# Eight-core gated linear attention plus mixture-of-experts layer: the token table's matmuls move behind the third head's output, the decay chain ahead of them

## The chip, the cores and the metric

One Trainium2 chip, all 8 cores, each with its own sequence of 2048 tokens; the cores do not exchange data. The metric is device time in microseconds (us) of the slowest core. Five engines are named below as the profile names them: PE (TensorE), DVE (VectorE), ACT (ScalarE), POOL (GpSimd) and SP (SyncE, here only a DMA queue). Each runs its own instructions in the order written and waits on semaphores.

## What is computed

Per core, for its `x` of 2048x1024:

```python
q, k, v = x@Wq, x@Wk, x@Wv            # 4 heads, 256 / 256 / 512 columns
gk = log_sigmoid(x@Wgk + bgk) / 16    # one decay per token and head
gc = cumsum(gk)                       # decay sums; within a chunk
A  = (q k^T) * exp(gc_t - gc_s), masked to s <= t
o  = A v + (q * exp(gc)) S            # S: 256x512 state of each head
S  = exp(gt) S + (k * exp(gt - gc))^T v
x  = layernorm(x + (rms(o) * silu(x@Wg)) @ Wo)
# mixture of experts, 8 experts, top 2 of a softmax over 8 logits
x  = layernorm(x + sum_k gate_k * (gelu(x@w_in[e_k]) @ w_out[e_k]))
```

## The kernel before

The attention part works through 16 tiles of 128 tokens (`for t in range(NT)`, once in each engine's function). Iteration `t` does three things at once, in an order written out by hand for every engine:

- the four heads of tile `t`: `at_mm` (scores, L464, L465), `o_mm` (output, L485 to L487) and `s_mm` (state update, L494, L496) on PE; `mask` (L964), `og` (L970, the gated and scaled output) and `s_out` (L978, L980, the new state) on DVE; `rms` (Square, Ln and Exp, L777 to L781) on ACT;
- the projections of tile `n = t + 1`: `gk`, `v`, `q`, `k`, `g` on PE (chunks of eight 128x512 matmuls, L404; L387 and L388 for `gk`). The decays of tile `n` go through all engines: `gk(n)` on PE, `softplus(n)` on ACT (L714 to L718) and then on DVE (L898, L900, writes `gsp`), `gc(n)` on PE (sums along the tile, L392, L393), `cumdecay(n)` on DVE (L906, L908, writes `gcs`, raises `v_gs`), `decays(n)` on ACT (L727, L728), and `gcb(n)` on PE (the sums spread over a whole 128x512 bank, L398), on which `rowdecay`, `pairmin` and `pairdecay` go on;
- what is left of older tiles: `wo(t-1)`, the output projection in four blocks of eight matmuls (L511), `res`, `mean`, `var`, `norm` (L990 to L1010), and the routing. For routing, `rank(t-2)` counts on PE (L551, L552) and DVE, and ends in `pk` (L1061), the place of each token within its expert. POOL makes six 128x128 one-hot tables from it (L304 to L306, semaphore `g_oh`), `tok_mm(t-2)` on PE multiplies them (four matmuls of 128x128, L560) and `tok_add(t-2)` on DVE adds the result to the token table `TL` (L1065, semaphore `v_tk`).

Three of these results share one PSUM bank, `T0`: `GK` (columns 32 to 35), `GC` and `GTT` (36 to 43) and `TOK` (64 to 319), and `gcb` writes all 512 columns of it. So `gk(n)` waited until `tok_add` had read `TOK`. `tok_mm(t-2)` stands after the second head's output and before the last `wo` block.

After the 16 tiles comes the dispatch (which tokens go to which of 39 blocks), the expert stage over these blocks, and the combine with the second layernorm. Weight tables for the experts are converted by long DMAs during the first 515 us or so of the attention part.

Of the kernel before, what the change touches and what calls it, by code (L numbers as in the profile page):

```python
# [16 lines left out]
NT = 16  # L17
# [29 lines left out]
def build_nc():  # L47
# [32 lines left out]
    with contextlib.ExitStack() as ctx:  # L80
# [283 lines left out]
        def pe_engine(e):  # L364
# [13 lines left out]
            def gk(n):  # L378
                e.wait_ge(s["v_xt"], n + 1)
                if n == 1:  # L380
                    e.wait_ge(s["a_d"], 1)
                if n == 2:
                    e.wait_ge(s["a_oga"], 1)
                if n >= 3:
                    e.wait_ge(s["v_tk"], n - 2)
                for c in range(8):
                    e.matmul(GK, xfm[:, cs(c)], wgk[:, cs(c, 4)], start=(c == 0), stop=False)  # L387
                e.matmul(GK, onesr[:, :], bgkr[:, :], start=False, stop=True).then_inc(s["p_gk"], 1)  # L388
# [5 lines left out]

            def gcb(n):
                e.wait_ge(s["v_gs"], n + 1)
                for h in range(NHEAD):
                    i = e.matmul(T0f[:, cs(h)], gsp[:, h:h + 1].broadcast_to([128, 128]), utri[:, :],  # L398
                                 start=True, stop=True)
                i.then_inc(s["p_gcb"], 1)  # L400
# [55 lines left out]
            def at_mm(t, h):  # L456
                if h > 0:
                    e.wait_ge(s["v_at"], 4 * t + h)
                else:
                    e.wait_ge(s["a_qt"], t + 1)  # L460
                    e.wait_ge(s["a_kt"], t + 1)
                    if t > 0:
                        e.wait_ge(s["a_ogb"], t)
                e.matmul(T1f[:, 0:128], kT[:, cs(2 * h)], qT[:, cs(2 * h)], start=True, stop=False)  # L464
                e.matmul(T1f[:, 0:128], kT[:, cs(2 * h + 1)], qT[:, cs(2 * h + 1)], start=False,  # L465
                         stop=True).then_inc(s["p_at"], 1)
# [23 lines left out]
            def s_mm(t, h):  # L490
                e.wait_ge(s["v_kd"], t + 1)
                if h > 0:
                    e.wait_ge(s["v_s"], 4 * t + h)
                e.matmul(PB[:, 0:512], kd[:, h * 256:h * 256 + 128], v_[:, cs(h, 512)],  # L494
                         start=True, stop=True)
                e.matmul(PB[:, 512:1024], kd[:, h * 256 + 128:h * 256 + 256], v_[:, cs(h, 512)],  # L496
                         start=True, stop=True).then_inc(s["p_s"], 1)
# [57 lines left out]
            def tok_mm(r):  # L555
                e.wait_ge(s["g_oh"], r + 1)
                e.wait_ge(s["v_rk"], r + 1)
                for v_k, base in ((COLO, 0), (COHI, 128)):
                    for kk in range(2):
                        i = e.matmul(TOK[:, base:base + 128], v_k[kk], ROWH[kk],  # L560
                                     start=(kk == 0), stop=(kk == 1))
                i.then_inc(s["p_tk"], 1)
# [24 lines left out]
            for t in range(NT):  # L587
                n = t + 1
                if t > 0:
                    wo(t - 1, 0, 0)  # L590
                o_mm(t, 0)
                at_mm(t, 1)
                if t >= 2:
                    rank(t - 2)
                if t > 0:
                    wo(t - 1, 0, 1)
                s_mm(t, 0)
                if t > 0:
                    wo(t - 1, 1, 0)
                o_mm(t, 1)  # L600
                at_mm(t, 2)
                if t >= 2:
                    tok_mm(t - 2)
                if t > 0:
                    wo(t - 1, 1, 1)
                s_mm(t, 1)
                if n < NT:
                    gk(n)
                    v(n, 0)
                o_mm(t, 2)  # L610
                at_mm(t, 3)
                if n < NT:
                    gc(n)
                    v(n, 1)
                s_mm(t, 2)
                if n < NT:
                    gcb(n)
                    v(n, 2)
                o_mm(t, 3)
                if n < NT:  # L620
                    q(n, 0)
                s_mm(t, 3)
                if n < NT:
                    v(n, 3)
                    q(n, 1)
                oga(t)
                if n < NT:
                    k(n, 0)
                    k(n, 1)
                ogb(t)  # L630
                if n < NT:
                    qtr(n)
                    g(n, 0)
                    g(n, 1)
                    ktr(n)
                if t > 0:
                    xptr(t - 1)
                if n < NT:
                    g(n, 2)
                if t > 0:  # L640
                    logits(t - 1)
                if n < NT:
                    g(n, 3)
                if t + 2 < NT:
                    xt(t + 2)
                if n < NT:
                    at_mm(n, 0)
# [58 lines left out]
        def act_engine(e):  # L706
# [121 lines left out]
            for t in range(NT):  # L828
                n = t + 1
                rms(t, 0)  # L830
                rms(t, 1)
                if n < NT:
                    softplus(n)
                rms(t, 2)
                if n < NT:
                    decays(n)
                if t > 0:
                    sumsq(t - 1)
                if n < NT:
                    rowdecay(n)  # L840
                    pairdecay(n)
                rms(t, 3)
                if t > 0:
                    rstd(t - 1)
                if n < NT:
                    q_out(n, 0)
                    q_out(n, 1)
                og_feat_a(t)
                og_feat_b(t)
                if n < NT:  # L850
                    q_feat(n)
                    silu(n, 0)
                    silu(n, 1)
                    k_feat(n)
                    silu(n, 2)
                if t > 0:
                    lg_out(t - 1)
                if n < NT:
                    silu(n, 3)
                if t > 0:  # L860
                    gate_exp(t - 1)
# [24 lines left out]
        def dve_engine(e):  # L886
# [176 lines left out]
            def tok_add(r):  # L1063
                e.wait_ge(s["p_tk"], r + 1)
                e.tensor_tensor(TL[:, :], TL[:, :], TOK, ALU.add).then_inc(s["v_tk"], 1)  # L1065
# [96 lines left out]
            for t in range(NT):  # L1162
                n = t + 1
                mask(t, 0)
                mask(t, 1)
                if t >= 2:
                    rank(t - 2)
                    gates(t - 2)
                og(t, 0)
                if t > 0:  # L1170
                    res(t - 1, 0)
                s_out(t, 0)
                mask(t, 2)
                og(t, 1)
                if t >= 2:
                    tok_add(t - 2)
                if t > 0:
                    res(t - 1, 1)
                    mean(t - 1)
                s_out(t, 1)  # L1180
                if n < NT:
                    softplus(n)
                mask(t, 3)
                if n < NT:
                    v_out(n, 0)
                og(t, 2)
                if n < NT:
                    cumdecay(n)
                if n < NT:
                    v_out(n, 1)  # L1190
                s_out(t, 2)
                if n < NT:
                    pairmin(n)
                    v_out(n, 2)
                if t > 0:
                    var(t - 1)
                og(t, 3)
                s_out(t, 3)
                if n < NT:
                    v_out(n, 3)  # L1200
                if t > 0:
                    norm(t - 1)
                if n < NT:
                    pairmask(n)
                    k_out(n, 0)
                    k_out(n, 1)
                    k_decay(n)
                    q_decay(n)
                if t == 0:
                    e.wait_ge(s["c_wo"], 16)  # L1210
                    for cc in range(16):
                        i = e.tensor_scalar(W3[:, cs(cc, 1024)], W3[:, cs(cc, 1024)],  # L1212
                                            gnw4[:, cc % 4:cc % 4 + 1], None, ALU.mult, ALU.bypass)
                    i.then_inc(s["v_wo"], 1)
                if t > 0:
                    xp_feat(t - 1)
                    route(t - 1)
                if t + 2 < NT:
                    x_feat(t + 2)
# [138 lines left out]
```

## Time and profile before

| what | value |
|---|---|
| median of 3 runs | 1219.3 us (1218.22 to 1219.87) |
| profiled execution, its own time | 1213.31 us |
| its span on the slowest core (core 1) | 1211.8 us; the eight cores 1198.5 to 1211.8 us |
| PE busy | 954.3 us, 79% of the span |
| DVE, ACT, POOL busy | 577.2, 415.9, 251.8 us |
| attention tiles t = 2 to 14 | from 179 to 712 us |
| granted TensorE clock, mean of the eight cores | 0.908 to 0.912 |

A row of the profile reads: start in us, duration, engine, line of the kernel, operation, what is written from what is read, count; in square brackets how long the engine stood idle before it and what released it. "PA" to "PD" and "T" are PSUM tiles, "BIG" and "WORK" are the two large SBUF tensors that hold most buffers. The granted clock is a share of full speed: 1.00 is 2.4 GHz and 0.50 is 1.2 GHz.

### The profile page before, as it was taken

The page shows a single profiled execution, that of the slowest core. Times are in us where ns is not written, and L with a number is a line of the kernel's source. Part 1 is how long each engine was busy: PE and PEld are TensorE (multiplying, and loading weights), DVE is VectorE, ACT ScalarE, POOL GpSimd, SP SyncE. Part 2 cuts the span into 40 slices and gives each one's busy share as a digit, 9 for nine tenths or more (in the row PEclk, how much of TensorE's full clock was granted, in tenths as well). Part 3 has the DMA queues.
Part 4 walks back from the last instruction along what each step waited for, and adds up shares of the span by engine and source line. Part 5 has one row for each costly group of instructions (what it writes and reads, how often), then busy time and mean ns, then how long its engine had stood idle before and what let it go on. Part 6 is the DMA issues. An engine that isn't in the chain of part 4 may idle for free.

```text
span 1211.8 us, 18833 instructions; the slowest of 8 cores (1198.5 to 1211.8 us)
## 1 busy us (share of the span) xinstructions
PE 954.3 (79%) x5698; PEld 485.4 (40%) x5698; DVE 577.2 (48%) x1402; ACT 415.9 (34%) x833; POOL 251.8 (21%) x293
## 2 busy tenths in 40 slices
PE   2248999999999999999999973599869987996200
PEld 1013445445444544454445431355435543542000
DVE  2004655655564565556555654234324432332487
ACT  1003454445444544453445350122212221221243
POOL 9000010110011011101110112333223331331462
PEclk9769999999999999999999996799989998998655
DMA  9999999999999999810000094122692257239485
GB/s 150 169 170 165 139 113 116 116 128 122 107 125 120 122 110 124 120 29 28 1 28 27 27 328 156 56 70 64 203 368 67 66 173 244 71 68 331 131 263 178
DMA packets 48912, 157.30 MB, mean 130 GB/s; under 512 B 13936, under 2 KB 14192, under 8 KB 46256
## 3 DMA queue, kind: packets, MB, share of 16 engines
q0 software_dynamic: 34272, 110.43, 53.1%
q1 hardware_dynamic: 14544, 45.67, 11.4%
q8 instruction: 50, 0.82, 0.3%
q14 instruction: 46, 0.38, 0.1%
HBM read 342.98 MB, written 60.56 MB: 333 GB/s over the span
## 4 chain that ended last, share of the span: by engine, by line
PE 65%; DMA 9%; POOL 6%; issue 5%; DVE 5%; DVEq 4%; ACT 3%; another core or an unknown queue 3%; ACTq 0%; POOLq 0%; SPq 0%
PE PA L404 26%; PE PA L511 6%; PE PC L701 5%; PE PD L702 5%; DMA WORK<-xrow,WORK 5%; PE T L367 4%; DMA BIG<-wk 3%; PE PA L679 3%; PE PA L677 2%; PE PB L677 2%; PE PB L679 2%; POOL WORK L305 2%; POOL WORK L306 2%; DVEq L1272 2%
## 5 line engine op out<-in xcount | busy, mean ns | idle before, releaser
L404 PE MATMUL PA<-BIG,WORK 128*128 128x512 bf16 x1536 | 363.0, 386 | 39.3 <-DMA BIG<-wv 18.2
L404 PEld LDWEIGHTS PA<-BIG,WORK 128*128 128x128 bf16 x1536 | 147.8, 100 | 203.9 <-issue 53.1
L304 POOL TENSOR_SCALAR WORK<-iota_s,pk 128x128 bf16<-128x128 bf16 x32 | 19.3, 604 | 656.2 <-DVE pk L1061 655.3
L511 PE MATMUL PA<-BIG,WORK 128*128 128x512 bf16 x512 | 132.4, 406 | 1.1 <-DVE BIG L1212 1.0
L701 PE MATMUL PC<-BIG,WORK 128*128 128x512 bf16 x312 | 121.8, 390 | 1.4 <-ACT WORK L874 1.4
L702 PE MATMUL PD<-BIG,WORK 128*128 128x512 bf16 x312 | 121.2, 388 | 0.0
L367 PE MATMUL T<-idbf_s,WORK 128*128 128x128 bf16 x880 | 69.7, 224 | 38.5 <-DMA WORK<-xrow,WORK 31.2
L870 ACT ACTIVATE WORK<-WORK 128x1024 bf16<-128x1024 f32 x39 | 41.2, 1057 | 161.0 <-DVE WORK L1246 157.2
L367 PEld LDWEIGHTS T<-idbf_s,WORK 128*128 128x128 bf16 x880 | 59.7, 100 | 66.0 <-issue 42.7
L321 POOL DMA_INDIRECT BIG<-wot,WORK x39 | 38.5, 988 | 206.9 <-DVE WORK L1261 201.5
L874 ACT ACTIVATE WORK<-T 128x1024 bf16<-128x1024 bf16 x39 | 39.9, 1023 | 106.8 <-PE T L367 106.8
L511 PEld LDWEIGHTS PA<-BIG,WORK 128*128 128x128 bf16 x512 | 50.2, 103 | 58.1 <-issue 13.8
L1260 DVE TENSOR_TENSOR WORK<-PC,BIG 128x512 bf16<-128x512 f32 x39 | 27.0, 692 | 93.5 <-PE PD L702 93.5
L677 PE MATMUL PA<-BIG,WORK 128*128 128x512 bf16 x160 | 62.7, 392 | 4.7 <-DMA BIG<-wit,WORK 4.7
L677 PE MATMUL PB<-BIG,WORK 128*128 128x512 bf16 x152 | 59.9, 394 | 5.5 <-DMA BIG<-wit,WORK 5.5
L679 PE MATMUL PA<-BIG,WORK 128*128 128x512 bf16 x160 | 62.5, 391 | 0.0
L679 PE MATMUL PB<-BIG,WORK 128*128 128x512 bf16 x152 | 59.7, 393 | 0.0
L957 DVE CAST WORK<-PA 128x512 bf16<-128x512 f32 x64 | 43.8, 685 | 25.7 <-PE PA L404 25.3
L1246 DVE TENSOR_TENSOR WORK<-PA,BIG 128x1024 f32<-128x1024 f32 x20 | 24.5, 1225 | 61.1 <-PE PA L679 58.4
L1246 DVE TENSOR_TENSOR WORK<-PB,BIG 128x1024 f32<-128x1024 f32 x19 | 23.3, 1225 | 63.6 <-PE PB L679 63.6
L931 DVE CAST WORK<-PA 128x512 bf16<-128x512 f32 x32 | 22.1, 692 | 58.8 <-PE PA L404 58.8
L769 ACT ACTIVATE WORK<-PA 128x512 bf16<-128x512 f32 x64 | 36.6, 596 | 37.3 <-PE PA L404 37.1
(216 smaller groups left out, 1503.1 us busy)
## 6 DMA issues: line engine op xcount, KB each, us to landing
wit<-win POOLq DMA_DIRECT2D x8, 2048.0 KB, 307.6
wot<-wout POOLq DMA_DIRECT2D x8, 2048.0 KB, 322.3
yrow<-WORK SPq DMA_DIRECT2D x39, 256.0 KB
out<-BIG SPq DMA_DIRECT2D x16, 512.0 KB, 3.3
WORK<-x SPq DMA_DIRECT2D x15, 512.0 KB, 14.1
BIG<-wit SPq DMA_DIRECT2D x3, 2304.0 KB, 9.0
BIG<-wot SPq DMA_DIRECT2D x3, 2304.0 KB, 16.3
BIG<-wv POOLq DMA_DIRECT2D x1, 4096.0 KB, 55.5
```

The source lines that it names most:

```text
L321: e.indirect_dma_start(out=BIG[:, base:base + WROW], out_offset=None, in_=wot, in_offset=bass.IndirectOffsetOnAxis(ap=widx[:, CHUNK[j]:CHU ...
L367: i = e.transpose(dst[:, cs(c)], src[:, base + c * 128:base + (c + 1) * 128], idbf[:, :])
L404: i = e.matmul(dst, xfm[:, cs(c)], W[:, base + c * stride:base + c * stride + 512], start=(c == 0), stop=(c == 7))
L511: i = e.matmul(PAH[half], ogT[:, cs(cc)], W3[:, cc * 1024 + half * 512:cc * 1024 + half * 512 + 512], start=(cc == 0), stop=(cc == 15))
L677: e.matmul(H[:, 0:512], xt[:, cs(c)], win_of(j, c * 1024, 512), start=(c == 0), stop=(c == 7))
L679: i = e.matmul(H[:, 512:1024], xt[:, cs(c)], win_of(j, c * 1024 + 512, 512), start=(c == 0), stop=(c == 7))
L701: e.matmul(PC[:, :], hc, wout_of(j, c * 1024, 512), start=(c == 0), stop=(c == 7))
L702: i = e.matmul(PD[:, :], hc, wout_of(j, c * 1024 + 512, 512), start=(c == 0), stop=(c == 7))
L870: e.activation(HS[j % 2], HF[:, :], AF.Gelu_apprx_tanh).then_inc(s["a_h"], 1)
L874: e.activation(HT, T0[:, :], AF.Copy).then_inc(s["a_ht"], 1)
L957: e.tensor_copy(v_[:, cs(c, 512)], v_bank(n, c)).then_inc(s["v_v"], 1)
L1246: e.tensor_tensor(HF[:, :], H[:, :], win_of(j, 8192, 1024), ALU.add).then_inc(s["v_hb"], 1)
```

## The change

`tok_mm(t-2)` moves from before the last `wo` block to behind the third head's output and fourth head's scores, between `v(n, 0)` and `v(n, 1)`. The decay chain moves ahead of it: `gk(n)` to right after the first state update, `gc(n)` before `v(n, 0)`, and on ACT and DVE `softplus`, `decays`, `cumdecay` with them. `tok_add(t-2)` moves behind `og(t, 2)`. Three waits change: `gk(n)` waits for the rank's read instead of the token table's add; `gcb(n)` now waits for that add; and `tok_mm` now waits until `cumdecay` has read the same bank.

```diff
@@ gk(n), gcb(n), tok_mm(r) on PE
                 if n >= 3:
-                    e.wait_ge(s["v_tk"], n - 2)
+                    e.wait_ge(s["v_rk"], n - 2)
...
             def gcb(n):
                 e.wait_ge(s["v_gs"], n + 1)
+                if n >= 3:
+                    e.wait_ge(s["v_tk"], n - 2)
...
             def tok_mm(r):
                 e.wait_ge(s["g_oh"], r + 1)
                 e.wait_ge(s["v_rk"], r + 1)
+                if r + 3 < NT:
+                    e.wait_ge(s["v_gs"], r + 4)
@@ PE, iteration t
                 s_mm(t, 0)
+                if n < NT:
+                    gk(n)
                 if t > 0:
                     wo(t - 1, 1, 0)
                 o_mm(t, 1)
                 at_mm(t, 2)
-                if t >= 2:
-                    tok_mm(t - 2)
                 if t > 0:
                     wo(t - 1, 1, 1)
                 s_mm(t, 1)
                 if n < NT:
-                    gk(n)
+                    gc(n)
                     v(n, 0)
                 o_mm(t, 2)
                 at_mm(t, 3)
-                if n < NT:
-                    gc(n)
+                if t >= 2:
+                    tok_mm(t - 2)
+                if n < NT:
                     v(n, 1)
@@ ACT, iteration t
                 rms(t, 0)
+                if n < NT:
+                    softplus(n)
                 rms(t, 1)
                 if n < NT:
-                    softplus(n)
+                    decays(n)
                 rms(t, 2)
-                if n < NT:
-                    decays(n)
@@ DVE, iteration t
                 mask(t, 2)
+                if n < NT:
+                    softplus(n)
                 og(t, 1)
-                if t >= 2:
-                    tok_add(t - 2)
                 if t > 0:
                     res(t - 1, 1)
                     mean(t - 1)
                 s_out(t, 1)
                 if n < NT:
-                    softplus(n)
+                    cumdecay(n)
                 mask(t, 3)
                 if n < NT:
                     v_out(n, 0)
                 og(t, 2)
-                if n < NT:
-                    cumdecay(n)
+                if t >= 2:
+                    tok_add(t - 2)
```

PE, iteration t = 2, from the second head's output to the third state update, before. Line 560 is `tok_mm`, 511 `wo`, 494 and 496 `s_mm`, 387 and 388 `gk`, 404 `v`, 392 and 393 `gc`.

```order
L465 MATMUL T<-WORK 128x128
L560 MATMUL T<-WORK 128x128 x4
L511 MATMUL PA<-BIG,WORK 128x512 x8
L494 MATMUL PB<-WORK 128x512
L496 MATMUL PB<-WORK 128x512
L387 MATMUL T<-wgk_s,WORK 128x4 x8
L388 MATMUL T<-bgkr_s,onesr 128x4
L404 MATMUL PA<-BIG,WORK 128x512 x8
```

The same stretch now; lines 564, 513, 496, 498, 392, 393, 406 and 400 are `tok_mm`, `wo`, `s_mm` (two), `gc` (two), `v` and `gcb`.

```order
L467 MATMUL T<-WORK 128x128
L513 MATMUL PA<-BIG,WORK 128x512 x8
L496 MATMUL PB<-WORK 128x512
L498 MATMUL PB<-WORK 128x512
L392 MATMUL T<-gsp,utri_s 128x4
L393 MATMUL T<-gsp,onesn_s 128x4
L406 MATMUL PA<-BIG,WORK 128x512 x8
L487 MATMUL PC<-WORK,At 128x512
L488 MATMUL PC<-BIG,WORK 128x512
L489 MATMUL PC<-BIG,WORK 128x512
L466 MATMUL T<-WORK 128x128
L467 MATMUL T<-WORK 128x128
L564 MATMUL T<-WORK 128x128 x4
L406 MATMUL PA<-BIG,WORK 128x512 x8
L496 MATMUL PB<-WORK 128x512
L498 MATMUL PB<-WORK 128x512
L400 MATMUL T<-utri_s,gsp 128x128 x4
```

So a `wo` block, a state update, `gc`, a `v` chunk, an output and a score block now stand before `tok_mm`, and only a `v` chunk and a state update between `tok_mm` and `gcb`.

DVE, the same iteration, now, from `mean` on. Lines 983 and 985 are `s_out(t, 1)`, 911 and 913 `cumdecay`, 969 `mask(t, 3)`, 962 `v_out`, 975 `og(t, 2)`, 1070 `tok_add`.

```order
L1005 TENSOR_TENSOR stv<-stv 128x1
L983 SCALAR_TENSOR_TENSOR BIG<-BIG,egtb,PB 128x512
L985 SCALAR_TENSOR_TENSOR BIG<-BIG,egtb,PB 128x512
L911 COPY gcs<-T 128x8
L913 TENSOR_TENSOR gcs<-gcs 128x4
L969 SCALAR_TENSOR_TENSOR At<-T,WORK 128x128
L962 CAST WORK<-PA 128x512
L975 SCALAR_TENSOR_TENSOR WORK<-PC,rhv,WORK 128x512
L1070 TENSOR_TENSOR TL<-TL,T 128x256
```

`cumdecay` stood behind `og(t, 2)` before, and `tok_add` ahead of `res(t-1, 1)`; now `cumdecay` follows `s_out(t, 1)` and `tok_add` follows `og(t, 2)`.

## Rows read from the trace of the kernel before

**Rows 1.** The waits of PE, 170 to 740 us: total us, times, longest.

```profile
PE T L560 <- POOL WORK L306: 31.4, 14, 2.6
```

**Rows 2.** PE in order of time, tile t = 8, around the wait: start, us, idle before.

```profile
427.08 0.22 PE L465 MATMUL T<-WORK 128*128 128x128 bf16 x1
429.54 0.38 PE L560 MATMUL T<-WORK 128*128 128x128 bf16 x4 [2.25 <-POOL WORK L306]
429.76 1.89 PE L511 MATMUL PA<-BIG,WORK 128*128 128x512 bf16 x8
431.49 0.38 PE L494 MATMUL PB<-WORK 128*128 128x512 bf16 x1
...
431.92 0.34 PE L387 MATMUL T<-wgk_s,WORK 128*128 128x4 bf16 x8
...
432.30 1.90 PE L404 MATMUL PA<-BIG,WORK 128*128 128x512 bf16 x8
...
434.74 0.22 PE L465 MATMUL T<-WORK 128*128 128x128 bf16 x1
435.01 0.36 PE L392 MATMUL T<-gsp,utri_s 128*128 128x4 f32 x2
...
435.44 1.89 PE L404 MATMUL PA<-BIG,WORK 128*128 128x512 bf16 x8
...
437.75 1.13 PE L398 MATMUL T<-utri_s,gsp 128*128 128x128 f32 x8
```

**Rows 3.** PE, the third head's scores in tiles t = 2, 9 and 15.

```profile
179.47 0.22 PE L465 MATMUL T<-WORK 128*128 128x128 bf16 x1
...
467.19 0.22 PE L465 MATMUL T<-WORK 128*128 128x128 bf16 x1
...
711.81 0.22 PE L465 MATMUL T<-WORK 128*128 128x128 bf16 x1
```

**Rows 4.** Stretches behind two waits: us, PE, PEld, DVE, ACT, POOL busy, granted clock, DMA.

```profile
387.50:391.50 4.00, 4.00 (x17) 1.69 (x17) 0.65 (x2) 0.00 (x0) 0.00 (x0) 0.59 1.03 107
429.60:433.60 4.00, 4.00 (x29) 2.09 (x30) 2.02 (x8) 0.68 (x3) 0.00 (x0) 1.00 1.02 112
```

**Rows 5.** DVE in order of time, the same tile t = 8.

```profile
428.87 0.75 DVE L970 SCALAR_TENSOR_TENSOR WORK<-PD,rhv,WORK 128x512 bf16<-128x512 f32 x1 [1.03 <-ACT rhv L781]
430.03 0.42 DVE L1065 TENSOR_TENSOR TL<-TL,T 128x256 bf16<-128x256 bf16 x1 [0.41 <-PE T L560]
431.77 0.69 DVE L990 SCALAR_TENSOR_TENSOR WORK<-PA,WORK 128x512 f32<-128x512 f32 x1 [1.31 <-PE PA L511]
...
433.14 0.75 DVE L978 SCALAR_TENSOR_TENSOR BIG<-BIG,egtb,PB 128x512 bf16<-128x512 bf16 x1
...
434.47 0.15 DVE L898 TENSOR_SCALAR gsp<-T 128x4 f32<-128x4 f32 x1
...
436.54 0.75 DVE L970 SCALAR_TENSOR_TENSOR WORK<-PC,rhv,WORK 128x512 bf16<-128x512 f32 x1 [0.43 <-ACT rhv L781]
437.21 0.16 DVE L906 COPY gcs<-T 128x8 f32<-128x8 f32 x1
437.44 0.16 DVE L908 TENSOR_TENSOR gcs<-gcs 128x4 f32<-128x4 f32 x1
```

**Rows 6.** ACT in order of time, the same tile t = 8.

```profile
435.05 0.60 ACT L777 ACTIVATE WORK<-PC 128x512 bf16<-128x512 f32 x1 [1.67 <-PE PC L487]
...
437.84 0.20 ACT L727 ACTIVATE ekdv<-gcs 128x4 f32<-128x4 f32 x1 [1.48 <-DVE gcs L908]
...
438.23 1.06 ACT L798 ACTIVATE WORK<-WORK 128x1024 bf16<-128x1024 f32 x1
```

**Rows 7.** The last tile, t = 15: PE in order of time, and a stretch.

```profile
720.62 0.38 PE L494 MATMUL PB<-WORK 128*128 128x512 bf16 x1 [1.36 <-DVE BIG L980]
...
723.05 0.38 PE L494 MATMUL PB<-WORK 128*128 128x512 bf16 x1 [0.99 <-DVE BIG L980]
```

```profile
720.00:724.00 4.00, 2.35 (x15) 1.01 (x15) 3.16 (x7) 3.16 (x10) 0.00 (x0) 1.00 1.01 323
```

## The prediction

> **What bounds the kernel now.** I read four views in this order: the page of the slowest core, the waits of PE, PE's own order of time in one tile, and DVE's and ACT's order of time beside it. The page says that PE is busy 79% of the span and leads the chain that ended last, so the attention part is to be read as a row of PE work with gaps. The waits of PE in that part have one large entry: the token table's matmuls wait 14 times for POOL's one-hot tables, 31.4 us in all [rows 1]. In a single tile the reader is to see three more things [rows 2]. PE has finished the third head's scores, idles 2.25 us, does the table in 0.22 us, and runs on. Later it idles twice for a moment in the decay chain: 0.21 us before `gc` (the scores that start at 434.74 let the next start at 434.80, it comes at 435.01) and 0.15 us before `gcb` (a `v` chunk of 1.73 us and a state update of 0.43 us from 435.44 end at 437.60, it starts at 437.75). Everything else in that tile follows without a gap.
>
> The wait has a second price. In the stretch behind one wait the granted clock is 0.59, a mixture of 1.2 and 2.4 GHz, and behind another it stays 1.00 [rows 4]. I price it from whole tiles. Tile t = 8 to t = 9, at 1.00 throughout, takes 467.19 - 427.08 = 40.11 us [rows 2, 3]. The 13 tiles from t = 2 to t = 15 take 711.81 - 179.47 = 532.34 us [rows 3], which is 10.9 us more than 13 x 40.11. Six of these 13 tiles have a slow `wo` block behind the wait, so one fall of the clock costs about 1.8 us.
>
> **The change part by part.** *The table's old wait.* POOL's part is not moved: its first input, `pk`, comes as early as before, so the tables are ready where the wait ended, 2.41 us after the point at which PE wanted them. PE now reaches the table after a `wo` block (1.73 us, 429.76 to 431.49), a state update (0.43), `gc` (0.43, 435.01 to 435.44), and the `v` chunk with output and scores (2.50, 432.30 to 434.80), all [rows 2]. That is 5.09 us of cover against 2.41, and the 31.4 us go. Of them 2.2 belong to t = 15, which I treat apart: 29.2 us for 13 tiles. If the cover were gone, the old wait would be back.
>
> *The clock.* With the wait goes what followed it: 10.9 us. This holds if the new waits below don't bring the clock down. The nearest row for that is the last tile, where PE waits 1.36 and 0.99 us with a little work between, and the granted clock of that stretch is 1.00 [rows 7]. So I take the whole 10.9; the other end is that none of it comes back.
>
> *The small waits for the decay chain.* `gk` is issued earlier by a `wo` block and an output; ACT does its softplus between two `rms`, and DVE's part fits in the 1.03 us that it idles before the second `og` [rows 5]. `gc` no longer waits, and `gcb` has a new condition, so 0.21 + 0.15 = 0.36 us a tile go: 4.7 us for 13 tiles and 0.7 for t = 0 and 1.
>
> *A new wait at the table.* `tok_mm` now waits for `cumdecay`. I lay out both engines from the third head's scores (427.08), moving every piece by the distances of the rows. The small `gk` block that now precedes them shifts both alike. PE: next start 427.13, plus 5.09, so it wants the table at 432.22. DVE: `og` starts at 428.87, 0.67 later (436.54 to 437.21) the residual at 429.54 (the `wo` block allows it 2.01 us after its start, at 429.14, so DVE is last); state update 1.37 later (431.77 to 433.14), next instruction 1.33 later (to 434.47), and `cumdecay` ends 0.39 after its start (437.21 to 437.60): 432.63 [rows 5]. PE starts 0.15 us after such an end [rows 2, 5], at 432.78. The wait is 0.56 us a tile, 7.3 us in 13 tiles. The lower bound is 0, the upper the 1.36 us of [rows 7], PE's longest wait for a DVE state update there. I take 0.56, since all its pieces are measured. Queued behind it are `v(n, 1)` and all the rest of PE's tile.
>
> *A new wait at the broadcast.* `gcb` now waits for `tok_add`, which stands behind `og(t, 2)`, which stands behind `rms(t, 2)`, which stands on ACT behind `decays`. ACT starts `decays` 0.24 us after `cumdecay` (437.60 to 437.84) and its next instruction 0.39 later [rows 6]; from the Square to `og` it is 1.49 us (435.05 to 436.54) [rows 5, 6]; then 0.67 to `tok_add` and 0.42 for it [rows 5]. So 432.63 + 0.24 + 0.39 + 1.49 + 0.67 + 0.42 + 0.15 = 435.99. PE: 432.78 + 0.22 + 1.73 + 0.43 = 435.16. The wait is 0.83 us, 10.8 us in 13 tiles. The bounds are 0 and, from [rows 7], 0.99. `mask(t, 3)` and a `v` eviction go into DVE's idle time before `og`, and cost nothing. They end at 432.63 + 0.2 + 0.65 = 433.5 or so and `og` is due at 434.75, so they would cost something only if it came over 1.2 us earlier.
>
> The rows show DVE reading `gcs` from the bank that PE's `gc` wrote, always with one engine after the other [rows 2, 5]. The Trainium skill, page "PSUM — Partial Sum Buffer", section "PSUM bank collisions raise a hardware error", says that accesses of two engines are to be kept apart by bank and not by address, which speaks against this move, since table, decay sums and broadcast share one. By addresses alone the table's matmuls would not wait for `cumdecay`, and the sum would be better by the 7.3 us; by the rule, and by the code, it is as above.
>
> *The last tile and the DMAs.* In t = 15 there is no decay chain. The state update that started at 720.62 hangs on DVE's chain: from 711.81 by the same distances 1.79 + 0.67 + 1.37 + 1.33 + 0.15 gives 717.12 [rows 2, 3, 5, 7], so 3.5 us earlier. No DMA is moved: the load of the next residual's `x` is issued after `norm` and wanted in the next tile, and no edit lies between the two.
>
> **The sum.** 29.2 + 10.9 + 4.7 + 0.7 + 3.5 - 7.3 - 10.8 = 30.9 us. The profiled execution took 1213.3 us, so the sum gives it 1182.4; the median of the runs stood 6.0 us above it, and I forecast that: 1219.3 - 30.9 = 1188.4 us. The expert stage and the combine follow the attention and only start earlier.
>
> **The rivals.**
> 1. *The new waits are hidden.* If ACT and DVE run a little earlier than I laid out, 18.1 us more are saved: 1170.3 us. For it speaks that the two waits are short differences of long sums; against it, that the same distances stand in every tile.
> 2. *The new waits are longer, or the clock does not come back.* With 1.36 and 0.99 us a tile instead of 1.39 together, 12.5 us are lost: 1200.9. With the waits as computed but none of the 10.9 us back: 1199.3. For it speaks that two more engines now stand in the path between `gc` and `gcb`.
> 3. *Slower: each of the two new waits pulls the clock down.* 26 falls of 1.8 us are 46.8 us, and 30.9 - 46.8 = -15.9: 1235.2 us. It decides from 30.9 / 1.8 = 17 falls on. For it speaks that an idle of at most 2.6 us [rows 1] did so six times in 13; against it the clock of 1.00 in [rows 7].
> 4. *The change doesn't do what it says*: the one-hot tables are late at the new place too, or the time was hidden behind something that ends last anyway. Then 1219 us. Against it speak 2.7 us of slack, and a PE that runs without a gap between the waits.
>
> **How the numbers follow.** The forecast with its own spread (1182 to 1195) has 0.60, rival 1 0.12, rival 2 0.20, rival 3 0.05, rival 4 0.03. A measurement of this kernel can tell about 0.2%, 2.4 us, from no change. Faster is the forecast with rivals 1 and 2: 0.92; same 0.03; slower 0.05. For a range that holds the time 8 times in 10 I take in rival 2 up to a little above its two values (1203) and go down to 1174, between the forecast and rival 1, leaving out most of rival 1, the upper part of rival 2, and rivals 3 and 4.
>
> **What would show it.** In the profile of the changed kernel the waits of PE should have no entry for POOL's tables in the loop; an entry of about 0.5 to 0.6 us, 13 times, before the table's matmuls, released by DVE's `gcs`; one of about 0.8 us before `gcb`, released by the table's add; a tile of 40.11 - 2.25 - 0.36 + 1.39 = 38.9 us; a granted clock near 1.00 from 180 to 710 us. The prediction is wrong if the new waits add up to over 2 us a tile, if a `wo` or `v` chunk behind them runs slow, or if the stages behind the attention get longer by what it gave.

## The result, and the profile after

| | before | changed kernel |
|---|---|---|
| median of all runs | 1218.76 us (4 runs) | 1186.3 us (4 runs) |
| ratio | 1 | 0.9739, 95% interval 0.9725 to 0.9753 |
| span by core | 1198.5 to 1211.8 us | 1171.0 to 1184.9 us |
| from the third tile's rank to the sixteenth's, mean of 8 cores | 532.7 us | 504.3 us |

The changed kernel is 32.5 us faster; 30.9 us were forecast. (One of its runs, at 1279 us, is a disturbed one and left out of the ratio.) The last line of the table takes `rank`'s first matmul on PE as the mark of a tile: 13 tiles lie between the marks of t = 2 and t = 15, so a tile takes 504.3 / 13 = 38.8 us; 38.9 were forecast.

The waits of PE in the changed kernel's loop are total us, times and longest:

```profile
PE T L400 <- DVE TL L1070: 8.9, 13, 1.0
PE T L564 <- DVE gcs L913: 6.6, 13, 0.8
```

The entry for POOL's tables [rows 1] is gone. In its place stand the two waits that the prediction named, each 13 times, with the releasers that it named. This is PE in order of time in tile t = 8 (start, us, what, idle before and releaser):

```profile
415.60 0.22 PE L467 MATMUL T<-WORK 128*128 128x128 bf16 x1
415.66 1.89 PE L513 MATMUL PA<-BIG,WORK 128*128 128x512 bf16 x8
417.39 0.38 PE L496 MATMUL PB<-WORK 128*128 128x512 bf16 x1
...
420.61 0.22 PE L467 MATMUL T<-WORK 128*128 128x128 bf16 x1
421.30 0.38 PE L564 MATMUL T<-WORK 128*128 128x128 bf16 x4 [0.47 <-DVE gcs L913]
421.52 1.89 PE L406 MATMUL PA<-BIG,WORK 128*128 128x512 bf16 x8
423.25 0.38 PE L496 MATMUL PB<-WORK 128*128 128x512 bf16 x1
423.46 0.38 PE L498 MATMUL PB<-WORK 128*128 128x512 bf16 x1
424.50 1.13 PE L400 MATMUL T<-utri_s,gsp 128*128 128x128 f32 x8 [0.66 <-DVE TL L1070]
```

It answers to [rows 2]. A listed wait is counted from the end of the last matmul, but in a row without gaps the next one starts about 0.16 us before that end. Counted from the moment at which PE could have started, the waits are 421.30 - 420.66 = 0.64 us and 424.50 - 423.68 = 0.82 us; the prediction had 0.56 and 0.83. Over the 13 tiles they are 6.6 / 13 + 0.16 = 0.67 and 8.9 / 13 + 0.16 = 0.84 us. The old wait, listed as 2.25, is 2.41 us in the same count.

DVE and ACT of the same tile answer to [rows 5, 6]. DVE:

```profile
420.75 0.16 DVE L911 COPY gcs<-T 128x8 f32<-128x8 f32 x1
420.99 0.16 DVE L913 TENSOR_TENSOR gcs<-gcs 128x4 f32<-128x4 f32 x1
421.24 0.29 DVE L969 SCALAR_TENSOR_TENSOR At<-T,WORK 128x128 bf16<-128x128 f32 x1
421.45 0.68 DVE L962 CAST WORK<-PA 128x512 bf16<-128x512 f32 x1
423.27 0.75 DVE L975 SCALAR_TENSOR_TENSOR WORK<-PC,rhv,WORK 128x512 bf16<-128x512 f32 x1 [1.14 <-ACT rhv L786]
423.94 0.41 DVE L1070 TENSOR_TENSOR TL<-TL,T 128x256 bf16<-128x256 bf16 x1
```

ACT:

```profile
421.40 0.21 ACT L732 ACTIVATE ekdv<-gcs 128x4 f32<-128x4 f32 x1 [4.17 <-DVE gcs L913]
421.51 0.19 ACT L733 ACTIVATE egtb<-gcs 128x4 f32<-128x4 f32 x1
421.78 0.60 ACT L782 ACTIVATE WORK<-PC 128x512 bf16<-128x512 f32 x1
```

Read them as one chain: `cumdecay` ends at 421.15, ACT's `decays` starts 0.25 later, the Square of the third head 0.38 after that, `og` 1.49 later, and the add ends at 424.35, 0.15 before `gcb` starts. The 4.17 us before `decays` show that ACT has nothing to do but is committed to `decays`: PE's third output was complete at 420.72 and the Square could have started at about 420.92 (the Square of the second head starts at 415.90, 0.19 after its output ends). It started 0.86 us after that.

The granted clock between 180 and 680 us, before and then in the changed kernel (us, busy of PE, PEld, DVE, ACT and POOL, clock, DMA share, GB/s):

```profile
180.00:680.00 500.00, 469.59 (x2904) 242.02 (x2905) 288.69 (x829) 228.38 (x511) 51.92 (x75) 0.98 0.68 86
```

```profile
180.00:680.00 500.00, 480.69 (x3020) 254.31 (x3077) 303.77 (x873) 243.94 (x539) 54.46 (x78) 1.00 0.73 93
```

No block in the loop runs at half speed any more. In the last tile matmuls still do. PE of the changed kernel there, on core 0:

```profile
689.72 0.39 PE L564 MATMUL T<-WORK 128*128 128x128 bf16 x4
692.13 0.42 PE L496 MATMUL PB<-WORK 128*128 128x512 bf16 x1 [2.02 <-DVE BIG L985]
692.34 0.63 PE L498 MATMUL PB<-WORK 128*128 128x512 bf16 x1
692.76 0.63 PE L487 MATMUL PD<-WORK,At 128*128 128x512 bf16 x1
```

The wait for the state update, 1.36 us in [rows 7], is 2.02 us now, and matmuls of 0.38 us take 0.63 behind it. The wait is 2.02 us on all eight cores; the clock falls behind it on four of them. The kernel before had a fall in its last tile too: on core 1, the one that the prediction read, it follows the table's wait of 2.24 us, ahead of the stretch in [rows 7].

```profile
714.50 3.09 PE L511 MATMUL PA<-BIG,WORK 128*128 128x512 bf16 x8
```

### The profile page after: what moved, and what is told of

Its sections match the earlier page's. It is cut to its first block, busy times and chain, and to the rows that moved or that the text cites. A ratio compares the mean times of both kernels' runs of the same rounds, so it can differ in the third digit from the quotient of the medians.

```text
span 1184.9 us, 18751 instructions; the slowest of 8 cores (1171.0 to 1184.9 us)
## 1 busy us (share of the span) xinstructions
PE 936.7 (79%) x5590; PEld 484.3 (41%) x5698; DVE 574.6 (48%) x1402; ACT 417.4 (35%) x833; POOL 251.9 (21%) x293
## 4 chain that ended last, share of the span: by engine, by line
PE 64%; DMA 10%; DVE 6%; issue 6%; DVEq 5%; ACT 4%; another core or an unknown queue 3%; POOL 1%; ACTq 0%; POOLq 0%; SPq 0%
PE PA L406 25%; PE PA L513 7%; PE PD L707 5%; PE PC L706 5%; DMA WORK<-xrow,WORK 5%; PE T L367 4%; DMA BIG<-wk 3%; PE PA L684 2%; PE PB L684 2%; PE PA L682 2%; PE PB L682 2%; DMA BIG<-wit,WORK 2%; ACT BIG L884 2%; DVEq L1277 2%
## 5 line engine op out<-in xcount | busy, mean ns | idle before, releaser
L406 PE MATMUL PA<-BIG,WORK 128*128 128x512 bf16 x1489 | 358.0, 387 | 43.8 <-DMA BIG<-wv 17.2
L513 PE MATMUL PA<-BIG,WORK 128*128 128x512 bf16 x496 | 120.7, 385 | 3.0 <-issue 1.5
L706 PE MATMUL PC<-BIG,WORK 128*128 128x512 bf16 x292 | 114.7, 393 | 0.0
L682 PE MATMUL PA<-BIG,WORK 128*128 128x512 bf16 x151 | 59.5, 394 | 6.9 <-DMA BIG<-wit,WORK 6.9
L684 PE MATMUL PA<-BIG,WORK 128*128 128x512 bf16 x160 | 62.9, 393 | 0.6 <-issue 0.2
L682 PE MATMUL PB<-BIG,WORK 128*128 128x512 bf16 x144 | 56.8, 394 | 5.8 <-DMA BIG<-wit,WORK 5.8
L684 PE MATMUL PB<-BIG,WORK 128*128 128x512 bf16 x152 | 59.8, 393 | 0.4
```

Source lines behind the costliest of these rows:

```text
L406: i = e.matmul(dst, xfm[:, cs(c)], W[:, base + c * stride:base + c * stride + 512], start=(c == 0), stop=(c == 7))
L513: i = e.matmul(PAH[half], ogT[:, cs(cc)], W3[:, cc * 1024 + half * 512:cc * 1024 + half * 512 + 512], start=(cc == 0), stop=(cc == 15))
L682: e.matmul(H[:, 0:512], xt[:, cs(c)], win_of(j, c * 1024, 512), start=(c == 0), stop=(c == 7))
L684: i = e.matmul(H[:, 512:1024], xt[:, cs(c)], win_of(j, c * 1024 + 512, 512), start=(c == 0), stop=(c == 7))
L706: e.matmul(PC[:, :], hc, wout_of(j, c * 1024, 512), start=(c == 0), stop=(c == 7))
```

## The experiments

Nine kernels ran. The theory was: in the loop PE is the path, the old wait cost its length and half the time a fall of the clock, and of the two new waits the second is the chain `cumdecay`, `decays`, `rms`, `og`, `tok_add`, which can be cut at any link. The rivals stand in the expectations. "Loop" is the distance from the third to the sixteenth tile's mark, mean of 8 cores: 532.7 us before, 504.3 us in the changed kernel. Times are medians of all runs of a kernel. Intervals are of the ratio to the kernel before.

**Decays behind the third rms.**

```diff
+                rms(t, 2)
                 if n < NT:
                     decays(n)
-                rms(t, 2)
```

> The changed kernel with one part undone: ACT's decays(n) stands behind rms(t, 2) again. My theory: the wait at the broadcast (8.9 us listed, about 0.82 us a tile from the moment PE could start) exists because decays waits for cumdecay ahead of rms(t, 2) and so delays og(t, 2) and tok_add. Then og comes 0.86 us earlier, the broadcast's wait goes to 0.0 to 0.1 us a tile, the table's wait stays at about 0.47 us, and the time is some 10 us under the changed kernel's, about 1176 us. Rival: DVE's own queue (mask, eviction of v) is what holds og(t, 2) back; then the wait stays over 0.5 us and the time is within 4 us of 1186.

1173.96 us, ratio 0.9626 (0.957 to 0.9682), loop 493.0 us. PE's waits in the loop:

```profile
PE T L564 <- DVE gcs L913: 6.6, 13, 0.8
...
PE T L400 <- DVE TL L1070: 0.2, 1, 0.2
```

The broadcast's wait went, the table's stayed as it was; 504.3 - 493.0 = 11.3 us over 13 tiles is 0.87 us a tile. DVE's own queue did not hold `og` back.

**The table one chunk later.**

```diff
+                if n < NT:
+                    v(n, 1)
                 if t >= 2:
                     tok_mm(t - 2)
-                if n < NT:
-                    v(n, 1)
```

> The changed kernel with the token table's matmuls one v chunk later, behind v(n, 1). My theory: the two new waits are not a sum of independent ones; the second is set by og(t, 2) alone. So the table's wait (6.6 us) goes to 0, the broadcast's grows from 8.9 us by the same 7 to 9 us, and the time is the changed kernel's within 2 us. Rival: the waits are independent, then about 7 to 8 us are saved (1178 us).

1188.07 us, ratio 0.9744 (0.9688 to 0.98), loop 504.6 us. The waits:

```profile
PE T L400 <- DVE TL L1070: 17.9, 13, 1.9
```

One wait is gone and the other longer by 9.0 us as listed; the one that went was 13 x 0.64 = 8.3 us, counted from the moment PE could start. The loop has not changed by more than 0.3 us, and that rest comes from the one core shown (core 1). Behind its longest wait the clock fell once:

```profile
502.67 1.13 PE L400 MATMUL T<-utri_s,gsp 128*128 128x128 f32 x8 [1.85 <-DVE TL L1070]
503.63 3.29 PE L406 MATMUL PA<-BIG,WORK 128*128 128x512 bf16 x8
```

Its loop takes 506.8 us. On the other seven cores this wait is at most 1.65 us, the clock does not fall, and the loop takes 504.2 to 504.4 us. What `gcb` waits for is set by `og`, and to arrive earlier only lengthens the wait.

**Both.** The edits of the two above together:

```diff
+                rms(t, 2)
                 if n < NT:
                     decays(n)
-                rms(t, 2)
@@ PE
+                if n < NT:
+                    v(n, 1)
                 if t >= 2:
                     tok_mm(t - 2)
-                if n < NT:
-                    v(n, 1)
```

> Both edits: decays behind rms(t, 2) and the table's matmuls behind v(n, 1). My theory: tok_add now follows og(t, 2) at once, and PE stands 0.6 us a tile before the broadcast instead of before the table, so the time equals that with decays late alone (1176 us) within 2 us. Rival: the two gains add, 1168 us.

1174.68 us, ratio 0.9641 (0.9596 to 0.9686), loop 492.7 us, against 493.0 with decays late alone. The gains do not add; PE waits at the broadcast instead of at the table:

```profile
PE T L400 <- DVE TL L1070: 5.9, 13, 0.8
```

**The table moved alone.** From the kernel before, with the decay chain left:

```diff
                 at_mm(t, 2)
-                if t >= 2:
-                    tok_mm(t - 2)
                 if t > 0:
                     wo(t - 1, 1, 1)
                 s_mm(t, 1)
+                if t >= 2:
+                    tok_mm(t - 2)
                 if n < NT:
                     gk(n)
@@ DVE
                 og(t, 1)
-                if t >= 2:
-                    tok_add(t - 2)
                 if t > 0:
                     res(t - 1, 1)
+                if t >= 2:
+                    tok_add(t - 2)
+                if t > 0:
                     mean(t - 1)
```

> The kernel before with only the table's matmuls moved, by one wo block and one state update, to right before gk(n), and its add behind the second residual on DVE; the decay chain stays where it was. 2.16 us of PE work then cover a wait of 2.41 us, so 0.25 us stay; gk(n) waits for the add, by the rows of before about 1.0 us; the idle time of a tile is 1.4 us, like the changed kernel's, and the granted clock stays at 1.00. Expected: within 4 us of 1186. Rival: without the decay chain moved ahead, gk, softplus and gc each wait in turn and over 2 us a tile are lost: 1195 us or more.

1192.88 us, ratio 0.9794 (0.975 to 0.984), loop 507.7 us. Both numbers were missed: the time lies between the 1186 us (within 4) expected and the rival's 1195. The loop is 3.4 us behind that of the changed kernel. The other 3 us or so between the two medians lie outside the loop: the third tile's mark comes 1.0 us later and the stretch from the sixteenth's to the end is 1.8 us longer (means of 8 cores); why stays open. The waits are those named, and one more:

```profile
PE T L387 <- DVE TL L1065: 10.9, 13, 1.1
PE T L398 <- DVE gcs L908: 3.1, 13, 0.6
PE T L560 <- POOL WORK L306: 1.1, 3, 0.5
```

`gcb`'s wait for `cumdecay`, small before, had been left out of the estimate. So most of the gain in the loop, 25.0 of 28.4 us, comes from moving the table by 2.2 us of work; the decay chain's move gives 3.4 us of loop beyond it, and opens the way to the versions below.

**One-hot tables on DVE, order as before.** The six instructions of POOL move to DVE's `rank`, behind `pk`, and `tok_mm` waits for DVE:

```diff
                 e.tensor_copy(pk[:, :], pki[:, :]).then_inc(s["v_pos"], 1)
+                e.wait_ge(s["p_kt"], min(r + 3, NT))
+                if r >= NT - 1:
+                    e.wait_ge(s["p_tk"], r)
+                e.drain()
+                for k in range(2):
+                    e.tensor_scalar(ROWH[k], iota[:, :], pk[:, k:k + 1], None, ALU.is_equal, ALU.bypass)
...
+                i.then_inc(s["v_oh"], 1)
```

> The kernel before, its order kept, with all six one-hot tables of a tile made on DVE right behind pk instead of on POOL. If the old wait was POOL's 4.5 us alone, then the tables are ready about 1 us after pk, the wait for them and the half clock behind it go (31.4 + 10.9 us), the wait before gc grows from 0.2 to about 0.6 us a tile because the second residual now waits for og and not for wo, and nothing new waits: about 43 us less than before, 1176 us. Rival: DVE, which then makes the tables ahead of og(t, 0), the residual, the state update and mask(t, 2), becomes the path, and PE waits for the scores' mask or the state: 1186 us or more.

1185.84 us, ratio 0.9718 (0.9692 to 0.9743), loop 501.3 us. DVE, then PE, in order of time:

```profile
414.48 0.17 DVE L1048 CAST pk<-pki 128x4 f32<-128x4 int32 x1
414.74 0.25 DVE L1054 TENSOR_SCALAR WORK<-iota_s,pk 128x128 bf16<-128x128 bf16 x1
...
418.86 0.28 DVE L953 SCALAR_TENSOR_TENSOR At<-T,WORK 128x128 bf16<-128x128 f32 x1
419.06 0.74 DVE L959 SCALAR_TENSOR_TENSOR WORK<-PD,rhv,WORK 128x512 bf16<-128x512 f32 x1
419.71 0.41 DVE L1061 TENSOR_TENSOR TL<-TL,T 128x256 bf16<-128x256 bf16 x1
```

```profile
417.19 0.39 PE L549 MATMUL T<-WORK 128*128 128x128 bf16 x4
417.42 1.89 PE L500 MATMUL PA<-BIG,WORK 128*128 128x512 bf16 x8
...
420.27 0.34 PE L376 MATMUL T<-wgk_s,WORK 128*128 128x4 bf16 x8 [0.53 <-DVE TL L1061]
```

The wait for the tables is gone without any reordering, so it was POOL's time alone; PE starts the table's matmuls at 417.19, 0.05 us after the scores. The trace of the kernel before agrees. POOL's first and last instruction for tile t = 8, which end 0.25 us before PE's start at 429.54 [rows 2]:

```profile
424.88 0.60 POOL L304 TENSOR_SCALAR WORK<-iota_s,pk 128x128 bf16<-128x128 bf16 x1 [37.72 <-DVE pk L1061]
...
428.58 0.71 POOL L306 TENSOR_SCALAR WORK<-iota_s,pk 128x128 bf16<-128x128 bf16 x1
```

But "nothing new waits" in the expectation was false: the tables take DVE 1.1 us, its 1.03 us of idle time before `og` [rows 5] are used up, the add ends late, and `gk` waits for it. The forecast of 1176 us was missed by 10. The time is the rival's 1186, but not by its mechanism: in the loop PE waits for the add, and neither for the scores' mask nor for a state.

**Two of six tables on DVE.** The same with ROWH alone on DVE.

```diff
@@ POOL
                 for k in range(2):
-                    e.tensor_scalar(ROWH[k], iota[:, :], pk[:, k:k + 1], None, ALU.is_equal, ALU.bypass)
...
@@ DVE, rank
+                for k in range(2):
+                    i = e.tensor_scalar(ROWH[k], iota[:, :], pk[:, k:k + 1], None, ALU.is_equal, ALU.bypass)
+                i.then_inc(s["v_oh"], 1)
```

> The kernel before with two of the six one-hot tables (the ROWH ones) on DVE, four left on POOL. PE's wait for the tables should fall from 2.25 to about 1.0 us a tile. This is a test of the clock: if the half clock behind the wait comes from a wait of over about 2 us, all 10.9 us of it come back though over 1 us of wait a tile is left, the granted clock from 172 to 700 us is 1.00, and the time is some 27 to 30 us under before, 1190 us. Rival: any wait of about 1 us brings it in half of the tiles, the granted clock stays at 0.98 and the time is 1200 us.

1194.27 us, ratio 0.9786 (0.9763 to 0.9808), loop 508.6 us. PE's waits, and its clock:

```profile
PE T L560 <- POOL WORK L305: 15.5, 13, 1.5
```

```profile
180.00:680.00 500.00, 483.11 (x3041) 251.69 (x3039) 307.79 (x892) 240.01 (x535) 39.01 (x52) 1.00 0.73 91
```

The wait is 1.19 us instead of 2.25, not 1.0 as expected, and the clock does not fall. The gain in time is 24.2 us, under the 27 to 30 expected. The two terms give 13 x 1.06 + 10.9 = 24.7 us; the loop is 24.0 us shorter. This separates them: the clock's 10.9 us come back though half of the wait stays.

**The add ahead of og.**

```diff
+                if t >= 2:
+                    tok_add(t - 2)
                 og(t, 2)
-                if t >= 2:
-                    tok_add(t - 2)
```

> The changed kernel with tok_add ahead of og(t, 2) on DVE, decays left where the change put it. If the broadcast's wait is only the chain decays, rms, og, tok_add, then cutting it at its last link does what moving decays did: DVE is idle 1.14 us there, the add fits in, the broadcast waits 0.0 to 0.1 us a tile, the tile is 38.72 - 0.82 = 37.9 us and the time about 1175 us, as with decays late. Rival: the late decays cost something of their own (the fourth rms or rowdecay), then only part of the 0.82 us comes back.

1174.16 us, ratio 0.9635 (0.9602 to 0.9668), loop 492.7 us. Cutting the chain at its last link gives what cutting it at its second did. The broadcast has no entry among PE's waits in the loop; the table's is left:

```profile
PE T L564 <- DVE gcs L913: 6.3, 13, 0.7
```

**cumdecay ahead of the state update.**

```diff
-                s_out(t, 1)
                 if n < NT:
                     cumdecay(n)
+                s_out(t, 1)
```

> The changed kernel with cumdecay ahead of s_out(t, 1) on DVE. The table's wait (0.64 us a tile from the moment PE could start, 0.47 listed) should go, because the two state instructions of 1.33 us no longer stand before cumdecay; decays and the third rms then come earlier too, og(t, 2) is bound by PE's output alone, and the broadcast still waits about 0.6 us for tok_add. Tile 38.72 - 0.64 - 0.22 = 37.9 us, time about 1175 us. Rival: the state update, 0.4 us later, now holds up PE at s_mm(t, 2); then nothing is won.

1175.17 us, ratio 0.9638 (0.9602 to 0.9675), loop 492.2 us. Only the add's wait is left:

```profile
PE T L400 <- DVE TL L1070: 5.4, 13, 0.4
```

**Both early.**

```diff
-                s_out(t, 1)
                 if n < NT:
                     cumdecay(n)
+                s_out(t, 1)
...
+                if t >= 2:
+                    tok_add(t - 2)
                 og(t, 2)
-                if t >= 2:
-                    tok_add(t - 2)
```

> The changed kernel with both edits, cumdecay ahead of s_out(t, 1) and tok_add ahead of og(t, 2). All idle time that the change left at the table and the broadcast should go: the tile is 38.72 - 1.46 = 37.3 us, 18 to 19 us are saved over 13 tiles against the changed kernel, and the time is about 1167 us, faster than every kernel so far. Rival: PE meets the next wait at once (the state for s_mm(t, 2), gsp before gc) and the time stays near 1175 us.

1168.14 us, ratio 0.9576 (0.9532 to 0.9619), loop 483.6 us. PE's tile, from the third head's scores to the chunk behind `gcb`, has no gap:

```profile
412.26 0.22 PE L467 MATMUL T<-WORK 128*128 128x128 bf16 x1
412.32 0.39 PE L564 MATMUL T<-WORK 128*128 128x128 bf16 x4
412.54 1.89 PE L406 MATMUL PA<-BIG,WORK 128*128 128x512 bf16 x8
414.27 0.38 PE L496 MATMUL PB<-WORK 128*128 128x512 bf16 x1
414.49 0.38 PE L498 MATMUL PB<-WORK 128*128 128x512 bf16 x1
414.70 1.05 PE L400 MATMUL T<-utri_s,gsp 128*128 128x128 f32 x8
415.59 1.89 PE L406 MATMUL PA<-BIG,WORK 128*128 128x512 bf16 x8
```

This beats both kernels: 504.3 - 483.6 = 20.7 us of loop less than the changed kernel, against 18 to 19 expected, and 49.1 us less than before.

## Why the prediction was right, and where its terms were off

The forecast was 1188.4 us and the median is 1186.3 us. Part of this closeness is luck, as the last point says. By its own steps:

- *The old wait is covered at the new place*: right. No entry for POOL is left in the loop, and the experiment with the tables on DVE shows that the wait was POOL's alone.
- *The clock's 10.9 us come back*: right, by the clock of 1.00 and by the experiment with two tables on DVE. But the row on which it leaned, the last tile at full clock [rows 7], does not hold in the changed kernel, where a wait of 2.02 us stands in that place and the clock falls. The kernel before had a fall just ahead of that row itself. The conclusion for the loop held all the same: the waits there are listed at 1.0 us at most, and none on eight cores has a fall behind it.
- *The wait at the table, 0.56 us*: measured 0.64 in tile t = 8 and 0.67 on average. *The wait at the broadcast, 0.83 us*: measured 0.82 and 0.84. Its chain is shown by cutting it at two links, `decays` ahead of `rms` and `og` ahead of `tok_add`; with `cumdecay` earlier it shrinks to 5.4 / 13 + 0.16 = 0.58 us.
- *The sum over 13 tiles*: the terms give 29.2 + 10.9 + 4.7 - 7.3 - 10.8 = 26.7 us; the loop got 532.7 - 504.3 = 28.4 us shorter. The step that was mis-sized is the old wait: it was taken as listed (2.25 us), while the new ones were counted from the moment PE could start. In one count it is 2.41, which adds 13 x 0.16 = 2.1 us. The new waits are 0.12 us a tile longer on average than laid out, which takes off 1.6 us. That makes 27.2, and about 1 us of the 28.4 stays unexplained.
- *The last tile, 3.5 us*: on the core read, the place named moved by 8.81 - 5.38 = 3.4 us, as worked out, but the term failed as a gain of the whole. The distance of 8.81 us had a fall of the clock in it (a `wo` block of 3.09 us instead of 1.89), which four of the eight cores did not have there. The distance from the sixteenth tile's mark to this update fell from 13.0 to 10.0 us, mean of 8 cores, so by 3.0. From the same mark to the dispatch's first matmul it is 50.0 us before and 48.1 us after, so 1.9 us. The other 1.1 us were lost behind the update, 0.5 before tile 14's rank and 0.6 between that and tile 15's. Both kernels run parts of that stretch at half clock; what the 1.1 us are stays open.
- *The first two tiles, 0.7 us*: not found. The third tile's mark comes at 178.1 us instead of 176.5, mean of 8 cores. In the other kernels it lies between 177.1 and 179.3, so what varies there is larger than the term; the cause of the 1.6 us stays open.
- *Nothing behind the attention changes*: right; from the dispatch's first matmul on, the span is 447.0 and 447.4 us.
- *The step from the profiled execution to the median, 6.0 us*: not found again. The changed kernel's profiled execution took 1186.42 us, where the sum gave 1182.4, and its median lies 0.1 us below that. So a gain that was 4.0 us too small in the profiled executions (26.9 for 30.9) and a step of 6.0 us that did not recur offset each other; that is the luck in 1188.4. The mean of the eight spans fell by 28.2 us, and core by core it is 23 to 34 us.

The rivals: the new waits were neither hidden nor near the 1.36 and 0.99 us of rival 2, the clock came back, and two short waits did not pull it down.

## What to carry to other kernels

Lay a moved step out by the distances between rows, engine by engine from one common event, and count all waits from the moment the engine could have started; it gave both new waits within about 0.1 us. When waits follow each other, ask for each what it is anchored to: arriving earlier at a wait whose release is fixed gains nothing (the table one chunk later), and cutting the releasing chain gained it all, at either of the two links that were tried. A small instruction with an early need (`cumdecay`, `tok_add`) belongs ahead of a long one in an in-order queue, if the engine is idle behind it anyway: two such swaps gave 20.7 us.

## What the runs showed of the hardware

- In the kernel before, each of the eight cores has 13 waits at the table of 1.95 to 2.6 us in an otherwise full stream. Behind 50 of these 104 the granted clock fell from 2.4 to 1.2 GHz (5 to 7 on each core, 6 on core 1, at about 1.8 us each by the prediction's estimate). Their length alone does not decide it: waits of 1.95 and of 2.6 us stand on both sides. With one wait of 1.19 us a tile, at most 1.55 (two tables on DVE), it did not fall. With one of 1.4 us a tile (the table one chunk later) it did not fall on the seven cores where the longest was 1.65 us, and fell once on the eighth, behind 1.85 us.
- A 128x128 one-hot comparison in bf16 takes POOL 0.60 to 0.79 us; six of them take POOL 4.4 us in a row (424.88 to 429.29) and DVE 1.1 us.
